# DLRM tower on one NeuronCore: which gathers stand before, between and behind the interaction dots

## The edit

`PAUSES` and `LANDED` are rewritten. dots(0) waits for groups (2,2) and (3,0), the 40th gather being the last of these. Group (3,1) is issued after dots(1), group (3,2) after dots(2), and dots(2) waits for (3,1) to have landed. In the rounds t >= 1 the turn of group (t+2, 2) on TensorE stands behind layer 2 instead of before the fourth block of layer 1, and ScalarE's copy of it behind the h2 activation.

```diff
-PAUSES = {(3, 2): 1}
-LANDED = {0: [(3, 0), (3, 1)]}
+PAUSES = {(3, 1): 1, (3, 2): 2}
+LANDED = {0: [(2, 2), (3, 0)], 2: [(3, 1)]}
@@ ScalarE, for t in range(TILES)
                 activate1(t)
-                for g in range(2, NG):
-                    move_group(t + 2, g)
+                if t == 0:
+                    for g in range(2, NG):
+                        move_group(t + 2, g)
                 if t + 1 < TILES:
                     evacuate(t + 1, 0, 2)
                 activate2(t)
+                if t >= 1:
+                    for g in range(2, NG):
+                        move_group(t + 2, g)
@@ TensorE, for t in range(1, TILES)
                 layer1(t, range(H1_ACT))
+                layer1(t, (H1_ACT,))
+                layer2(t)
                 for g in range(2, NG):
                     turn(t + 2, g)
-                layer1(t, (H1_ACT,))
-                layer2(t)
```

## The program it belongs to

```python
e = jnp.stack([tbl_0[ids[:, 0]], ..., tbl_25[ids[:, 25]]], axis=1)          # 512 x 26 x 128
combined = jnp.concatenate([dense[:, None, :], e], axis=1)                  # 512 x 27 x 128
interactions = jnp.einsum('bnd,bmd->bnm', combined, combined)               # 27 x 27 dots a sample
z = jnp.concatenate([dense, interactions[:, _TRIU_I, _TRIU_J]], axis=1)
h = jnp.concatenate([z, dense], axis=1)
h = jnp.maximum(h @ W_top1 + b_top1, 0.0)                                   # 607 -> 512
h = jnp.maximum(h @ W_top2 + b_top2, 0.0)                                   # 512 -> 256
y = h @ W_top3                                                              # 256 -> 1
```

## The kernel as it stood

| what | us |
|---|---|
| median of 3 runs | 127.44 (127.31 to 128.08) |
| the profiled execution | 127.45 |
| its span | 125.6 |
| TensorE matmul busy | 108.4 (86%) |
| VectorE busy | 84.3 (67%) |
| ScalarE busy | 78.4 (62%) |
| GpSimd busy | 56.3 (45%) |

### Its profile

How to read it: one execution, slowest core, us unless ns; L and a number is a source line. 1 busy time by engine, 2 the same in 40 slices (tenths; PEclk the granted TensorE clock), 3 DMA queues, 4 the chain that set the end, 5 groups by cost and what they waited for, 6 DMA issues and landing times.

```text
span 125.6 us, 2622 instructions
## 1 busy us (share of the span) xinstructions
PE 108.4 (86%) x1036; PEld 94.9 (76%) x1036; DVE 84.3 (67%) x169; ACT 78.4 (62%) x146; POOL 56.3 (45%) x61
## 2 busy tenths in 40 slices
PE   0089998999999999999990599889799997999992
PEld 0065886888888888888880599789689996999890
DVE  5599699999999989977415029969501981385002
ACT  4194929999998997949533029957912693249020
POOL 3377878988788787887786000008700000000000
PEclk9999999999999999999999558999999999999999
DMA  3899999993698998621121000000110000000000
GB/s 73 277 410 398 378 397 393 290 356 84 203 364 197 377 236 310 270 69 46 42 60 44 21 5 0 0 5 23 42 26 5 0 0 5 0 0 8 0 0 1
DMA packets 5582, 17.00 MB, mean 135 GB/s; under 512 B 1473, under 2 KB 1729, under 8 KB 5442
## 3 DMA queue, kind: packets, MB, share of 16 engines
q1 hardware_dynamic: 3890, 13.64, 30.3%
q0 software_dynamic: 1536, 3.15, 9.0%
q10 hardware_dynamic: 144, 0.05, 0.4%
HBM read 16.83 MB, written 0.00 MB: 134 GB/s over the span
## 4 chain that ended last, share of the span: by engine, by line
POOL 39%; PE 26%; issue 19%; DVE 6%; ACT 5%; DMA 3%
POOL rows L329 39%; PE acc_ps L691 10%; PE dots_ps L664 8%; DVE z L347 5%; DMA ids_sb<-ids 3%; ACT z L370 3%; PE turn_ps L705 3%; PE acc_ps L682 2%; PE turn_ps L715 1%; PE acc_ps L715 1%; PE turn_ps L637 1%; ACT cols L370 1%; ACT h L458 1%; DVE h L554 0%; DVE y_sb L559 0%
## 5 line engine op out<-in xcount | busy, mean ns | idle before, releaser
L329 POOL DMA_INDIRECT rows<-tbl,ids_sb x48 | 54.1, 1127 | 17.6 <-issue 13.7
L498 DVE TENSOR_SCALAR onehot<-ids_row,row_number 128x1024 fp32r<-128x1024 int32 x49 | 33.3, 748 | 2.2 <-PE acc_ps L606 1.5
L370 ACT ACTIVATE z<-dots_ps 30x128 f32<-30x128 f32 (+5 forms) x80 | 19.7, 246 | 14.3 <-PE dots_ps L664 13.1
L347 DVE COPY z<-dots_ps 30x128 f32<-30x128 f32 (+5 forms) x80 | 21.0, 263 | 11.1 <-issue 6.9
L664 PE MATMUL dots_ps<-cols 128*64 128x52 f32 x512 | 19.0, 240 | 7.4 <-DMA rows<-tbl,ids_sb 4.4
L664 PEld LDWEIGHTS dots_ps<-cols 128*64 128x64 f32 x512 | 18.2, 157 | 8.6 <-issue 7.5
L596 PE MATMUL acc_ps<-onehot,table_hi 128*128 128x512 f32 x68 | 17.7, 413 | 7.0 <-ACT table_hi L370 7.0
L596 PEld LDWEIGHTS acc_ps<-onehot,table_hi 128*128 128x128 f32 x68 | 13.4, 201 | 10.4 <-issue 6.8
L370 ACT ACTIVATE table_hi<-table_raw 128x1024 fp32r<-128x1024 f32 (+1 forms) x16 | 15.0, 974 | 7.8 <-DMA table_raw<-picked_tables 7.7
L606 PE MATMUL acc_ps<-onehot,table_lo 128*128 128x512 f32 x68 | 17.3, 407 | 0.0
L511 DVE TENSOR_TENSOR table_lo<-table_raw,table_hi 128x1024 fp32r<-128x1024 f32 (+1 forms) x16 | 17.1, 1111 | 0.0
(11 more groups left out here) (43 smaller groups left out, 75.3 us busy)
## 6 DMA issues: line engine op xcount, KB each, us to landing
table_raw<-picked_tables SPq DMA_DIRECT2D x14, 512.0 KB, 7.2
ids_row<-ids_picked SPq DMA_DIRECT2D x7, 512.0 KB, 4.8
table_raw<-w SPq DMA_DIRECT2D x1, 1536.0 KB, 8.4
rows<-tbl,ids_sb POOLq DMA_INDIRECT x48, 4.2
w_sb<-w SPq DMA_DIRECT2D x1, 512.0 KB, 10.7
table_raw<-picked_tables SPq DMA_DIRECT2D x2, 128.0 KB, 4.6
dense_sb<-dense SPq DMA_DIRECT2D x1, 256.0 KB, 9.5
ids_sb<-ids ACTq DMA_DIRECT2D x1, 52.0 KB, 4.3
```

The costliest lines, as they stand in the source:

```text
L329: nc.gpsimd.indirect_dma_start(rows[:, t % GATHER_RING, n, :], None, tables[f][:, :], index).then_inc(rows_in[t][g], 16)
L347: last = copy(z[QUAD * q:QUAD * q + rows_of, t % 2, :, QUAD * s + b0:QUAD * s + b1], src.rearrange("i b c -> i c b"))
L370: return nc.scalar.activation(dst, src, ACT.Copy)
L498: nc.vector.tensor_scalar(onehot[:, c], ids_row[:, pair % IDS_RING], row_number[first_row][:, c:c + 1], None, ALU.is_equal).then_inc(oneho ...
```

## On the chip

Run time went down by 4.0%.

The changed kernel takes 122.53 us (median of 4 runs, 122.19 to 123.11) against 127.60 us (median of 4) for the kernel before: ratio 0.9604, 95% interval 0.9554 to 0.9653, faster by 4.0%. The prediction was 122.9 us (122.0 to 124.6). The profiled execution took 123.11 us, with a span of 121.3 us; it is the longest of the four.

A forecast was written before the change was run, and what follows sets the result against it. The prediction took dots(0)'s wait for gathers 41 to 44, with the fallen clock behind it, as the bound. Its terms -6.0 + 0.1 + 1.4 = -4.5 took 127.45 to 122.9 us, range 122.0 to 124.6.

The forecast's parts named there:

- What held dots(0): Before tile 0's dots: only gathers 41 to 44 hold it, costing 4.41 us of waiting and 1.66 us at low clock.
- Edit 1: dots(0) waits for 40 gathers, follows tile 1's turns at 66.24 in full clock; z copies start 6.04 us earlier.
- Edit 2: Gathers 41 to 44 start after dots(1) and dots(2) waits for them: +0.1 us, bounds 0 and 0.15.
- T: The end of dots(1), 84.31 us in the kernel before; times of the following stretch count from it.
- Edit 3: Gathers 45 to 48 start after dots(2); the last starts at U + 5.13 and is there at U + 8.00.
- U: The end of dots(2), 95.88 us in the kernel before; times up to dots(3) count from it.
- Edit 4: Last group's turn and copy go behind layer 2 of tile 1; dots(3) at U + 10.05 instead of U + 8.67: +1.4.
- The sum: Whole kernel: -6.0 + 0.1 + 1.4 = -4.5 us, from 127.45 to 122.9 us.
- the case without them (122.1): Rival at the last turn: its rows land in time, only +0.65 us is lost, 122.1 us; chance 8%.
- The clock did not fall before dots(3): Rival claimed it falls to 1.2 GHz around the last turn, slowing dots(3) by 2.4 us to 125.3; chance 8%.
- Gathers beside the layers: Rival after dots(1): gathers take 1.50 to 1.97 us, 127.3 to 131.1 us; 3% no gain, 3% slower.
- A rule: DMA landing estimated at 2.15 us for 64 KB, giving 122.1 us; the prediction used the trace's 2.87 us instead.

The follow-up runs named there:

- oldplace: Kernel before with the changed kernel's pauses and waits, the last group's turn left before the fourth block of layer 1; 125.74 us, ratio 0.9909.
- warm96: Kernel before plus 96 extra matmuls of tile 0's dots between tile 1's turns and the wait for 44 gathers; 126.98 us, ratio 0.9988.
- warmshort: Kernel before plus two wide matmuls between tile 1's turns and the wait for 44 gathers; 125.55 us, ratio 0.9884.
- warm: Kernel before plus 128 extra matmuls of tile 0's dots between tile 1's turns and the wait for 44 gathers; 126.45 us, ratio 0.9959.
- before_again: Kernel before, unchanged, run once more for its trace; 128.24 us, ratio 1.0012.
- warmwide: Kernel before plus four wide matmuls between tile 1's turns and the wait for 44 gathers; 126.31 us, ratio 0.9941.

## Afterwards

### Why the prediction was right, point by point

**What held dots(0).** Right: only the landing of gathers 41 to 44 did. The run with the shorter wait alone shows it, and dots(0) follows the turns at once (predicted 66.24, measured 66.89, with the turns themselves 0.71 later).

**Edit 1.** Predicted -6.04, measured -6.06. The split was right too: dots(0) starts 4.48 us sooner behind the turns, where 4.4 was put, and its first half takes 1.58 us less, where 1.66 was put.

**Edit 2.** Predicted dots(2) at T + 7.04, measured T + 7.11. Two of its terms were off and cancelled, so that the number is this close is luck. The first gather behind the pause started at T + 0.76 instead of T + 0.42, outside my bounds: the 0.30 us between two gathers is not what a gather needs behind a wait. The three other profiles with this pause show 0.76 to 0.77. And the reader followed the gather's start by 2.60 us instead of 2.87: the prediction had taken the 2.87 from a wait that ended at 1.2 GHz. The pitch of 1.25 us held.

**Edit 3.** Predicted last gather U + 5.13, measured U + 5.14. It landed for the turn at U + 7.74 instead of U + 8.00, by the same 0.27.

**Edit 4.** Predicted +1.38, measured +0.84; this is the step that was mis-sized, by 0.54. Half of it is the 0.27 of the landing. The other half is the path from the turn to dots(3), put at 2.05 us and measured at 1.77: the copy took 1.02 us instead of 1.10, and I had taken 0.26 us from ScalarE's end to dots(3) from a release by z copies, where behind the copy to `cols` it is 0.05 (99.13 + 1.02 to 100.20). Layer 2 ended later than put (the turn could start at U + 7.39, not U + 7.27), as without the turn it reached VectorE's h1 column before that was written, and took 2.25 us instead of 1.95 (in the trace its weight loads wait 0.21 us for that column). So the landing was late by 0.35 us, not 0.73. The experiments split the +0.84 into 0.44 for the place and 0.39 to 0.40 for the landing.

**The sum.** -5.1 us instead of -4.5, and 122.53 instead of 122.9 us. The kernel before measured 127.60 beside it instead of 127.45, which hides 0.15 of the difference.

**The rivals.** The landings were in the way, by 0.15 us before dots(2) (0.08 put) and 0.40 before dots(3) (0.73 put); the case without them (122.1) was nearer than its 8% says. The clock did not fall before dots(3), whose preceding gaps were 0.17 and 1.11 us; but with the turn in its old place, behind a wait of 3.14 us, it fell in eight of ten runs, so the rival names a mechanism that does occur in this kernel. Gathers beside the layers took 0.94 to 0.95 us, not 1.5.

**A rule.** The 2.0 us plus bytes/436e3 of the Trainium skill (page "DMA: Bandwidth & Descriptors", section "Anatomy of one DMA") gave an estimate of 2.15 us; the runs show 2.53 to 2.62 from a gather's start to its reader at full clock, between that and the 2.87 that I used.

### What to carry to other kernels

Before a wait for data is moved, look whether it is needed there at all: here dots(0) waited for rows that only tile 3 reads, and dropping that wait brought 6 us, while placing the gathers anew with pauses gave 1 of them back. Look at the granted clock behind an idle TensorE and count it twice where it fell, for the wait and for the slower matmuls behind it (here 4.4 and 1.6 us). And when an instruction is moved behind others so that its data may arrive, price the rest of its chain (the copy, the reader) at the new place: 0.44 us of the 0.84 were that.

### What the runs showed of the hardware

**A wait's tail is longer at the low clock, it seems.** From the start of a gather to the matmul that needs it: 2.60 us (twice in the changed kernel, once with the turn in its old place) and 2.53 to 2.62 in other versions, all at full clock; 2.87 in the kernel before and 2.90 in its second profile (67.47 to 70.37), both at 1.2 GHz. The rows themselves come hardly later there: their last bytes land 2.01 and 2.08 us after the gather's start, and 1.90 to 2.04 in five landings at full clock (twice in the changed kernel, and in oldplace, warm96 and warmshort). What differs is the time from these bytes to the matmul, 0.82 and 0.86 us against 0.56 to 0.65. That the clock is the cause is likely and was not tried by itself.

**A gather behind a semaphore wait starts 0.65 us later than a memset there.** Behind the pauses a memset started 0.11 to 0.13 us after the end of the last matmul, a gather 0.76 to 0.78.

**A fetch of instructions may delay a gather.** With 128 more matmuls ahead of the wait, a 16 KB fetch fell directly before the rows of gather 44, the last sixteenth of the rows came 2.45 us after the gather's start instead of 1.90 to 2.08, and dots(0) 3.61 us after it. With 96 matmuls, or with 4 wide ones in the trace, dots(0) followed the gather by 2.62 and 2.55 us. So about 1.0 us was lost at the same clock, and only some 0.4 of it lies in the late rows; the rest has no row. It was seen in one trace, and that the fetch was the cause, and not chance, was not tried.

**The kernel before is less steady than its successors.** Most of its runs lay near 126.0, near 127.25 or near 128.2 us. The groups go with the clock in part: every run under 126.9 us, on the four chips of these experiments, has a mean clock of 0.986, every run with 0.973 took 127.1 us or more, so TensorE spent about half as long at 1.2 GHz in the fastest group. The place of gather 44 against the end of tile 1's turns moved by whole gathers between profiles of versions whose code is the same up to there: 1.54 to 1.56 us behind them (before, warm, before_again), 0.29 and 0.30 behind (warmshort, warm96), 0.86 ahead (warmwide). A kernel that waits for gather 44 pays for this; the later versions don't. A version that doesn't wait for 44 gathers is not wholly steady either, as the run of 123.06 us without pauses shows; its lateness lay in the table selection. That the place of gather 44 makes the groups of times is open, since no profile of the kernel before fell into the group near 126.0.
